# One block for the last layer's router instead of one block for each pair of images

## The edit

The two calls of `route` for the last layer become one call of a new function, `route_both`, which covers all eight tiles. VectorE normalises pair 1 only; pair 0 is read from `env.ahead`. TensorE transposes pair 0 and multiplies it with the router's weights, issues 24 `keep_busy` matmuls, waits for pair 1 to be normalised, and does the same for pair 1. VectorE takes both pairs' logits after that. The buffers of the router hold eight tiles, and the constant row of the transposed input is set in two places. The exponential is requested before the indices are looked up, and not after. `route` keeps only the form that layer L2f uses.

```diff
@@ causal_setup @@
-                chain(nc.gpsimd.memset(w.route_xT[CH:CH + 1, 1, :], 1.0))
+                for k in range(1, 2 * IMAGES // PAIR, 2):
+                    chain(nc.gpsimd.memset(w.route_xT[CH:CH + 1, k, :], 1.0))
@@ new function @@
+def route_both(nc, env, w):
+    banks, ident, E = env.banks, env.ident, w.experts
+    normal = (env.ahead, env.xn)
...
+        @block.vector
+        def _(dve):
+            chain = Chain(dve, steps)
+            normalise(nc, chain, env.s, env.xn, env.X[:, PT:TILES, :], 1e-5, True)
+            dve.sem_inc(normed, 1)
+            dve.wait_ge(logits_done, 2)
+            for ip in range(IMAGES // PAIR):
+                chain.free(nc.vector.tensor_copy(w.logits[:, span(ip * PT, PT), :],
+                                                 banks[:, 4 + ip, 0:PT * E].rearrange("p (t e) -> p t e", e=E)))
+            chain.wait()
+            for t in range(TILES):
+                chain.free(nc.vector.max(w.top[:, t, :], w.logits[:, t, :]))
+            chain.wait()
+            chain(nc.vector.tensor_tensor(w.margin[:, :], w.top[:, :, 1], w.top[:, :, 0], ALU.subtract))
+            dve.sem_inc(margin_ready, 1)
+            for t in range(TILES):
+                chain.free(nc.vector.max_index(w.topi[:, t, :], w.top[:, t, :], w.logits[:, t, :]))
+            chain.wait()
+            chain.free(nc.vector.tensor_copy(w.expert[:, :, :], w.topi[:, :, 0:2]))
...
+        @block.gpsimd
+        def _(pool):
+            for ip in range(IMAGES // PAIR):
+                if ip == 1:
+                    pool.wait_ge(normed, 1)
+                for lo, hi, at in ((0, C, 0), (P, C, C)):
+                    nc.gpsimd.tensor_copy(w.M[:, span(ip * PT, PT), at:at + hi - lo], normal[ip][:, :, lo:hi]).then_inc(kept, 1)
+            pool.wait_ge(kept, 4)
+
+        @block.scalar
+        def _(act):
+            load_function(nc, env, ACT.Exp)
+            for n in range(2 * IMAGES // PAIR):
+                act.wait_ge(turned, n + 1)
+                nc.scalar.activation(w.xT[0:CH, n, :], banks[0:CH, n, :], ACT.Copy).then_inc(xT_ready, 1)
+            act.wait_ge(margin_ready, 1)
+            nc.scalar.activation(w.margin[:, :], w.margin[:, :], ACT.Exp).then_inc(exp_done, 1)
+
+        @block.tensor
+        def _(pe):
+            for ip in range(IMAGES // PAIR):
+                if ip == 1:
+                    keep_busy(nc, env, 7, 24)
+                    pe.wait_ge(normed, 1)
+                turn_tiles(nc, banks[:, 2 * ip:2 * ip + 2, :], normal[ip], ident, turned)
+                pe.wait_ge(xT_ready, 2 * ip + 2)
+                for t in range(PT):
+                    ins = dense(nc, banks[:, 4 + ip, t * E:(t + 1) * E], lambda k, r: w.xT[0:r, 2 * ip + k, t * P:(t + 1) * P],
+                                lambda k, r: w.wr[0:r, k, :], w.r_rows)
+                ins.then_inc(logits_done, 1)
@@ build @@
             if layer == "L3a":
-
-                for ip in range(IMAGES // PAIR):
-                    route(nc, env, x, ip, False)
+                route_both(nc, env, x)
```

More of the change, by code:

```diff
@@ L1590, in _, with route @@
                 ins.then_inc(out_done, 1)
-def route(nc, env, w, ip, first):
+def route(nc, env, w, ip):
     R, xn, banks, ident, E = env.R, env.xn, env.banks, env.ident, w.experts
@@ L1604, in _ @@
             chain = Chain(dve, steps)
[L1605 to L1609, removed]
+            normalise(nc, chain, env.s, xn, R, 1e-6, False, tiles=(2, PT))
             dve.sem_inc(normed, 1)
-            if first:
-                store_residual(nc, chain, env, ip, True)
+            store_residual(nc, chain, env, ip, True)
             dve.wait_ge(logits_done, 1)
@@ L1635, in _ @@
                 dst = w.M[:, span(ip * PT, PT), at:at + hi - lo]
[L1636 to L1640, removed]
+                nc.gpsimd.tensor_tensor(dst, xn[:, :, lo:hi], w.nw2_row[:, None, lo:hi].to_broadcast([P, PT, hi - lo]),
+                                        ALU.mult).then_inc(kept, 1)
             pool.wait_ge(kept, 2)
@@ L1647, in _ @@
                 act.wait_ge(turned, c + 1)
-                nc.scalar.activation(w.xT[0:CH, c, :], banks[0:CH, c, :],
-                                     ACT.Identity if first else ACT.Copy,
-                                     scale=w.nw2[:, c:c + 1] if first else 1.0).then_inc(xT_ready, 1)
+                nc.scalar.activation(w.xT[0:CH, c, :], banks[0:CH, c, :], ACT.Identity,
+                                     scale=w.nw2[:, c:c + 1]).then_inc(xT_ready, 1)
             act.wait_ge(margin_ready, 1)
@@ L1655, in _ @@
         def _(pe):
[L1656 to L1660, removed]
+            turn_second_image(nc, pe, env, xn, ident, turned, normed)
             for t in range(PT):
@@ L1664, in _ @@
             ins.then_inc(logits_done, 1)
+def route_both(nc, env, w):
+    banks, ident, E = env.banks, env.ident, w.experts
+    normal = (env.ahead, env.xn)
+    with stage(nc, env.names) as (block, sem):
+        steps = sem("steps")
+        normed, turned, xT_ready, kept = sem("normed"), sem("turned"), sem("xT_ready"), sem("kept")
+        logits_done, margin_ready, exp_done = sem("logits_done"), sem("margin_ready"), sem("exp_done")
+        @block.vector
[17 more added lines that the diff above has]
+            chain.free(nc.vector.tensor_copy(w.expert[:, :, :], w.topi[:, :, 0:2]))
+            dve.wait_ge(exp_done, 1)
+            chain(nc.vector.tensor_scalar(w.g1[:, :], w.margin[:, :], 1.0, None, ALU.add))
+            chain(nc.vector.reciprocal(w.g0[:, :], w.g1[:, :]))
+            chain.free(nc.vector.tensor_copy(w.weight[:, :, 0], w.g0[:, :]))
+            chain(nc.vector.tensor_tensor(w.weight[:, :, 1], w.margin[:, :], w.g0[:, :], ALU.mult))
+        @block.gpsimd
[26 more added lines that the diff above has]
+                ins.then_inc(logits_done, 1)
@@ L2275, in build @@
                     if layer == "L2f":
-                        route(nc, env, x, ip, True)
+                        route(nc, env, x, ip)
                     elif layer == "L3a":
@@ L2327, in expert_buffers @@
     if x.shared:
-        x.xT = sb("route_xT", [CH + 1, 2, PN])
-    x.logits, x.margin, x.g0, x.g1 = sb("logits", [P, PT, n]), sb("margin", [P, PT]), sb("g0", [P, PT]), sb("g1", [P, PT])
-    x.top, x.topi = sb("top", [P, PT, 8]), sb("topi", [P, PT, 8], U32)
+        x.xT = sb("route_xT", [CH + 1, 2 * IMAGES // PAIR, PN])
+    routed = TILES if x.shared else PT
+    x.logits, x.margin = sb("logits", [P, routed, n]), sb("margin", [P, routed])
+    x.g0, x.g1 = sb("g0", [P, routed]), sb("g1", [P, routed])
+    x.top, x.topi = sb("top", [P, routed, 8]), sb("topi", [P, routed, 8], U32)
     x.slot_index, x.tile_expert = env.slot_index, sb("tile_expert", [1, 2 * SORTED_TILES[n]], I32)
```

## The program it belongs to

```python
t = t + _L3_ffn_ref(_ln_t(t), ...)        # _ln_t: layer norm over the 192 channels, eps 1e-5

def _L3_ffn_ref(x, Wg_s, Wu_s, Wd_s, Wg_r, Wu_r, Wd_r, W_router, expert_bias):
    xf = x.reshape(-1, D)                              # 1024 x 192
    ...
    logits = xf @ W_router + expert_bias               # 1024 x 8
    top_vals, top_idx = jax.lax.top_k(logits, 2)
    rw = jax.nn.softmax(top_vals, axis=-1)
    ...
    return (shared_out + routed_out).reshape(B, S, D)
```

## Where the time went without the edit

| | us |
|---|---|
| median of three runs | 1312.92 |
| the three runs | 1300.1, 1312.92, 1314.35 |
| the profiled execution's own time | 1306.22 |
| span of the profiled execution | 1304.5 |
| TensorE busy | 1056.9 (81% of the span) |
| VectorE busy | 593.9 (46%) |
| ScalarE busy | 397.9 (31%) |
| GpSimd busy | 127.8 (10%) |
| mean granted TensorE clock | 0.902 of full speed |

### Profiler output for the unedited kernel

One profiled execution on the slowest core, in us unless ns is written; L12 is line 12 of the kernel. 1 busy time (PEld: TensorE's weight loads), 2 busy tenths in 40 slices (PEclk: granted clock), 3 DMA queues, 4 the chain that ended last, 5 costly groups with the idle time before them and its releaser, 6 DMA issues. The chain is left out here.

```text
span 1304.5 us, 25384 instructions
## 1 busy us (share of the span) xinstructions
PE 1056.9 (81%) x9592; PEld 675.0 (52%) x9592; DVE 593.9 (46%) x1621; ACT 397.9 (31%) x892; POOL 127.8 (10%) x179
## 2 busy tenths in 40 slices
PE   0999999988998798889698269966888989457993
PEld 0667667656565465546555135533555554434552
DVE  6171416324335172736647524425562472434653
ACT  2123222331413262504225014420441251113651
POOL 2000000000000000000100244333000000030004
PEclk9998999999999898978799569987989898678997
DMA  8200000000000000071000321116200000011112
GB/s 225 91 3 3 1 1 3 2 1 2 2 2 2 1 1 1 2 319 45 1 1 2 116 73 58 60 40 233 103 2 1 1 2 1 1 49 55 60 40 76
DMA packets 23997, 54.76 MB, mean 42 GB/s; under 512 B 2965, under 2 KB 20086, under 8 KB 22874
## 3 DMA queue, kind: packets, MB, share of 16 engines
q1 hardware_dynamic: 20712, 45.00, 10.1%
q0 software_dynamic: 3072, 7.34, 1.8%
q10 hardware_dynamic: 114, 1.04, 0.3%
HBM read 40.82 MB, written 12.45 MB: 41 GB/s over the span
## 5 line engine op out<-in xcount | busy, mean ns | idle before, releaser
L229 PE MATMUL banks<-xT,weights 96*96 96x512 f32 (+3 forms) x288 | 143.6, 648 | 1.2 <-ACT xT L630 0.9
L1277 ACT ACTIVATE work<-banks,nmax 128x128 f32<-128x128 f32 (+1 forms) x288 | 97.0, 423 | 83.2 <-DVE nmax L1312 67.7
L195 PE MATMUL banks<-mask,ident 128*128 128x256 bf16 x408 | 70.6, 346 | 48.1 <-DMA work<-slots_out,slot_index 20.6
L1985 DVE COPY gw<-gu 128x1152 f32 x88 | 64.1, 772 | 63.9 <-issue 36.9
L1312 DVE TENSOR_REDUCE nmax<-banks 128x4 f32<-128x512 f32 (+1 forms) x72 | 68.8, 956 | 48.8 <-PE banks L1207 48.3
L229 PEld LDWEIGHTS banks<-xT,weights 96*96 96x96 f32 (+3 forms) x288 | 51.8, 187 | 72.3 <-issue 65.0
L195 PEld LDWEIGHTS banks<-mask,ident 128*128 128x128 bf16 x408 | 50.4, 124 | 67.9 <-DMA work<-slots_out,slot_index 21.0
L702 ACT ACTIVATE work<-banks 98x1024 f32<-98x1024 f32 (+1 forms) x48 | 49.1, 1023 | 109.0 <-PE banks L569 109.0
L569 PE MATMUL banks<-Q,K 64*98 64x196 f32 (+2 forms) x960 | 73.3, 291 | 9.6 <-ACT work L702 9.5
L1222 PE MATMUL banks<-small,work 128*128 128x128 f32 x432 | 61.6, 280 | 15.9 <-ACT work L1285 13.4
L569 PEld LDWEIGHTS banks<-Q,K 64*98 64x98 f32 (+1 forms) x960 | 62.1, 170 | 23.4 <-issue 22.0
(11 more groups left out here) (274 smaller groups left out, 1762.8 us busy)
## 6 DMA issues: line engine op xcount, KB each, us to landing
gu<-in_L2f_gu SPq DMA_DIRECT2D x1, 6912.0 KB, 19.2
xin<-slots_in SPq DMA_DIRECT2D x44, 128.0 KB, 2.0
gu<-in_L3f_gu SPq DMA_DIRECT2D x1, 5184.0 KB, 16.8
dn<-in_L2f_dn SPq DMA_DIRECT2D x1, 4608.0 KB, 31.4
slots_out<-y SPq DMA_DIRECT2D x44, 96.0 KB, 1.6
slots_in<-zeros SPq DMA_DIRECT2D x1, 3072.0 KB, 24.3
dn<-in_L3f_dn SPq DMA_DIRECT2D x1, 2592.0 KB, 23.9
gu<-in_L2f_gu SPq DMA_DIRECT2D x1, 2304.0 KB, 8.2
```

Source lines behind the costliest of these rows:

```text
L195: nc.tensor.matmul(out, env.ident16[:, :], env.mask16[:, :, :], start=True, stop=True)
L229: ins = nc.tensor.matmul(out, lhs(k, rows), rhs(k, rows), start=(k == 0), stop=(k == 1))
L1277: ins = nc.scalar.activation(w.Pr[:, s % 2, j, 0:n], S(s)[:, j // 2, j % 2, 0:n], ACT.Exp, bias=w.nmax[:, s % 4, j // 2, j % 2:j % 2 + 1])
L1985: ins = nc.vector.tensor_copy(w.gw[:, par, b, :], w.gu[:, bass.ds(e, 1), :].rearrange("p o f -> p (o f)"))
```

## Measured

The kernel now needs 0.84% less time.

| | before | after |
|---|---|---|
| median, 20 runs of each | 1307.72 us | 1299.83 us |
| lowest to highest | 1299.34 to 1327.58 us | 1291.38 to 1316.3 us |
| span of the profiled execution | 1304.5 us | 1302.0 us |
| mean granted TensorE clock | 0.902 | 0.898 |

The ratio of after to before is 0.9916, with a 95% interval of 0.9892 to 0.994. On 1307.72 us that is 11.0 us less, between 7.8 and 14.1 us. The plain medians of the table take in all runs and differ by 7.9 us; the ratio leaves out those that the chip slowed as a whole.

What follows compares the result with a forecast made beforehand. It took the router blocks as bound by a serial chain across engines, not by any engine's throughput; 1312.9 us less 10, leaning slightly to the lower measured runs, gave 1302 us, range 1291 to 1309.

Steps and rivals of the forecast that it cites:

- the step that was mis-sized: Between the pairs on TensorE: 24 idle matmuls take 4.0 us and hold pair 1 back until about 1129.6, some 5 us.
- pair 0's part: Start of the merged router block: TensorE turns pair 0, waits for ScalarE's table, and ends 16 products at about 1125.6.
- Pair 1 and the tail: End of the merged block: pair 1's turn, copy and products take about 4.0 us at full clock, not 5.8; tail follows.
- the step on its rise: TensorE's clock during the idle matmuls between the pairs: rises from half to full speed after about 3 us of such work.
- The longer tail: From the last product to the sort: the old 3.3 us plus about 1 us for eight tiles instead of four.
- the forecast of 10 us for the stretch: Router's start to the sort's start: the sort would start near 1138, 10 us earlier than with two blocks costing 28.8 us.
- The forecast of 1302 us: Whole kernel: 1312.9 us less 10, leaning slightly to the lower measured runs; chance 0.62 for within 1%.
- The outside of the stretch: The sort and the experts, behind the router block: should keep their lengths within 2 us.
- The feared loss of clock: Experts' first matmuls: more at half clock, idle matmuls too, gain eaten, 1316 us; slower by over 1% had chance 0.04.

## Afterwards

### Why the prediction was right, and the step that was mis-sized

**The main cause of the gain.** The change shortens the stretch from the router's start (ScalarE's table load) to the sort's start from 28.9 to 19.4 us, by 9.4 us before rounding. The whole kernel gained 11.0 us by the ratio of the runs, with an interval of 7.8 to 14.1 us, so the stretch makes up most of it. The stretch is a serial chain across engines, so taking links off it shows in the time. Both parts of the change were run alone. With only pair 0's rows taken from the attend stage, still in two blocks, the stretch took 23.4 us (5.5 less). With only the two blocks merged, both pairs normalised inside, it took 24.0 us (4.9 less). Together they save 9.4 us, 0.9 us less than the sum, and that difference lies in the clock: it rose later in the changed kernel than in the one only merged, so TensorE got to pair 1 5.1 us after its first idle matmul and not 4.6, and needed 4.1 us for pair 1 and not 3.7. The rows ahead remove 5.3 us of VectorE's normalising in front of TensorE. One block removes one tail (picks, weights, barrier; 3.3 us in the old block, but the tail that stays is 1 us longer) and runs pair 0's products while VectorE normalises pair 1. What the tail is worth by itself, no run shows.

**Right: pair 0's part.** The prediction had TensorE done with pair 0 6.4 us after the start, its products at half clock, later than VectorE's 5.3 us. Measured were 1134.24 - 1128.18 = 6.1 us and 5.2 us. The prediction also had the products wait for ScalarE, whose first copy comes behind its table load. The load took 1.28 us in every trace, and TensorE sat idle 1.43 us waiting for ScalarE's copies. The Trainium skill, in ScalarE: Activation LUTs, section "What ACT_TABLE_LOAD costs", gives about 1283 ns for the load; the traces agree.

**Mis-sized: the idle matmuls.** The prediction priced the 24 idle matmuls between the pairs at 4.0 us, from 28 in the sort that took 4.61 us, and said that the clock rises after about 3 us of such work. They took 5.28 us, all at half clock, and the clock rose only 0.6 us after the last of them had ended. On the path, from the end of pair 0's products to pair 1's transposes, that is 4.9 us for the 4.0 forecast. With the blocks only merged 24 took 4.74 us, and with twice as many in the changed kernel 48 took 6.73 us. The price depends on when the clock rises, and one trace shows one such moment. From the windows' mean clock, the rise came 5.9 us after the first idle matmul in the changed kernel, 4.0 us after it with the blocks only merged and 2.7 us after it with 48 idle matmuls.

The Trainium skill, in TensorE: Matmul & The Clock Gate, section "What's actually happening", says that the throttled state is the default, that activity releases it, and that the moment of the change varies by half a microsecond either way. The traces agree that the clock is at the lower level once TensorE has stood idle for some time (the granted clock was 0.50 from 1121 us on in the old first router block, some 4 us after TensorE's last matmul) and rises under unbroken work. The spread here is wider: up to the rise, TensorE has the same work in the changed kernel and in the one with 48 idle matmuls, and the rises lie 3.1 us apart.

**Pair 1 and the tail: the times right, one reason only in part.** Pair 1 was expected wholly at full clock in 4.0 us and took 1143.27 - 1139.16 = 4.1 us. But its transposes began at half clock and took 1.43 us (1.04 us wholly at full clock, 1.92 us wholly at half); only the products ran at full clock throughout. With all of it at full clock, as in the kernel with the blocks only merged, pair 1 took 3.7 us. That the clock rose just in time for the products is luck, since the step on its rise was 3 us off. The longer tail was expected at 4.3 us and took 1147.57 - 1143.27 = 4.3 us. The 0.9 us too little for the idle matmuls was partly offset by 0.4 us too much for pair 0, so the forecast of 10 us for the stretch came out as 9.4 us.

**The absolute time, in part luck.** The forecast of 1302 us took 10 us for the stretch and 0.9 us more, without a mechanism, off a median of three runs of 1312.9 us. The median of 20 runs of the kernel before is 1307.7 us, 5.2 us lower, and the changed kernel's is 1299.8 us. The stretch bears out the mechanism; that the whole time came within 2.2 us of the forecast says less.

**The outside of the stretch.** The prediction held the sort and the experts to within 2 us; they took 156.5 us before and 154.4 us after, 2.1 us less. That isn't the change's doing as far as the runs show: seven traces gave 154.2 to 156.9 us, and two traces of one and the same kernel, the one without idle matmuls, 154.4 and 156.9 us. The 1.6 us between the stretch's 9.4 and the 11.0 us of the ratio is likewise inside the interval, the plain medians differ by 7.9 us, and nothing here traces a rest to a stage.

**The feared loss of clock came, and cost nothing that shows.** The prediction's strongest rival was that more of the experts' first matmuls would run at half clock and eat the gain. In the changed kernel's trace the 28 idle matmuls in the sort took 5.76 us where they had taken 4.61, and the granted clock in the microsecond of the experts' first matmuls was 0.51 where it had been 1.00. Yet the experts began 9.4 us after the sort's start in both, and the sort and the experts together took 2.1 us less.

**The idle matmuls were not what won.** The rival reading, that they warm TensorE and so pay for themselves, falls for the stretch. Without them it took 16.4 us in both traces taken, 3.0 less than with them. They bring pair 1's transposes and products from 1.92 + 3.58 to 1.43 + 1.95 us, 2.1 us, and hold TensorE back for 5.1 us. Nor did the part behind the stretch lose by their absence (154.4 and 156.9 us). That the whole kernel is faster without them is not shown: two measurements gave ratios to the kernel before of 0.9935 and 0.9861, on either side of 0.9916, with intervals half a per cent wide or more on each side, and the kernel with 48 of them, whose stretch is the longer by 1.1 us, gave 0.9852.

### What to carry to other kernels

In a stretch where engines hand one another small work and meet at barriers, price the links: here, a 5.3 us normalisation was worth about its own length, 5.5 us in two blocks and 4.6 us in one. Before putting idle matmuls ahead of real ones, compare what the real ones gain with how long the idle ones hold the engine at half clock; 2.1 us saved on the transposes and products didn't repay 5.1 us of waiting. When a change is worth under 1%, time the stretch inside the trace beside the whole runs, and not the span of one trace: the spans of the two profiled executions differed by 2.5 us where the stretch had gained 9.4 us.

### What the runs showed of the hardware that was not expected

- The code ahead of the router, the same but for one memset, ended anywhere from 1116.0 to 1128.1 us after the start in five traces, and at 1130.3 and 1146.8 us in the two of the kernel without idle matmuls, each the longest of four runs. Between before and after, 5 of the 9 us had gathered by 300 us. In the two stretches from 100 to 200 and from 200 to 300 us the granted clock averaged 0.95 and 0.98 before, and 0.91 and 0.93 after. Why it differed, no run shows.
- Doubling the idle matmuls added 1.1 us to the block and not 2.6 us or more, since the clock rose 3.1 us sooner after the first of them than it had in the changed kernel's trace: the wait for them grew by 1.5 us, and pair 1's transposes, now wholly at full clock, gave 0.4 us back.
- After 2.4 us without work TensorE still had the full clock at the changed kernel's router block, and turned pair 0 in 1.05 us; the clock fell some 1.5 us into the block, while TensorE waited for the first copies, and pair 0's products took 3.58 us instead of the 1.95 us that pair 1's took.
